# One block for cross attention and FFN attention: buffers shared with the expert weights, and FFN batch 0 projected inside the last cross batch

### What does this kernel compute?

```python
x = x + jnp.tanh(g_xattn[0]) * _L0_xattn_ref(_layernorm(x, axis=-1), ctx_2048, ctx_2048, L0_xattn_gamma)
x = x + jnp.tanh(g_ffn[0]) * _L0_ffn_ref(_layernorm(x, axis=-1), L0_ffn_ln1_w, ...)

# _L0_xattn_ref: 8 heads of 16 rows, length 256
qk = jnp.einsum('bhdq,bhdl->bhql', qh, kh) * scale
sm = jax.nn.softmax(qk, axis=-1)
ret = jnp.einsum('bhql,bhdl->bhdq', sm, vh)

# start of _L0_ffn_ref
x = rmsnorm(hidden_states, ln1_w)
q = (x @ wq).reshape(B, S, HQ, D).transpose(0, 2, 1, 3)
k = (x @ wk).reshape(B, S, HKV, D).transpose(0, 2, 1, 3)
v = (x @ wv).reshape(B, S, HKV, D).transpose(0, 2, 1, 3)
q = q * cos + rotate_half(q) * sin
k = k * cos + rotate_half(k) * sin
```

### Which lines change?

The two blocks become one, without a barrier. The large cross-attention buffers no longer have space of their own: they are views into the array that later holds the expert weights, and the FFN's small tiles get permanent space beside them. Waits on semaphores stand where the barrier was. FFN batch 0 is normalized before the last cross batch; its transposes and its chunks 0, 1 and 2 are issued by TensorE between the steps of the last cross batch. The division, the residual and the root arguments of cross batch 15 move into VectorE's stream of FFN batch 0, behind its second row maximum. Nearly all other lines of the diff are moved or indented.

```diff
-        nc.all_engine_barrier()
...
+        q_t = late[:, 1024:1024 + 2 * HQ * S].rearrange("p (u h s) -> p u h s", u=2, h=HQ)
...
+        def head_bank(b):
+            return tp_b if later(b) else pj_b[1]
...
+        q_stack = within_gu(0, 4096).bitcast(BF16).rearrange("p (j h l) -> p j h l", j=RING, h=XH)
+        k_stack = within_gu(16384, 4096).bitcast(BF16).rearrange("p (j h l) -> p j h l", j=RING, h=XH)
...
+        probs = within_gu(51200, 4096).rearrange("p (n j t l) -> p n j t l", n=4, j=2, t=2)
```

More of the change, by code:

```diff
@@ new lines, in build @@
+        islot = sb("islot", [P, 2, TOPK], I32)
+        iblank = sb("iblank", [P, 2, TOPK], I32)
+        wsum = sb("wsum", [P, 1])
+        wmax = sb("wmax", [P, 1])
+        wrec = sb("wrec", [P, 1])
+        fs = {n: sem("f_" + n) for n in (
+            "wo", "init", "pool_init", "zr", "htp", "ht", "proj", "cs", "rope", "v", "s", "max", "exp", "rinv",
+            "norm", "ptp", "pt", "otp", "ot", "y", "resid", "rstd", "xn", "rtp", "rt", "logit", "rmax", "rexp",
+            "route", "prefix", "slot", "mix", "weights", "copies", "at_blank", "sup", "ssilu", "smul", "sdown", "sout")}
@@ new lines, in build, with pe_head_transpose @@
+        logit_b, prefix_b = tp_b[:, H:H + E], tp_b[:, H + E:H + 2 * E]
+        def head_bank(b):
+            return tp_b if later(b) else pj_b[1]
+        def pe_head_transpose(pe, b):
+            pe.wait_ge(fs["zr"], b + 1)
+            if later(b):
+                pe.wait_ge(fs["ht"], 2 * b)
+            if later(b, 3):
+                pe.wait_ge(fs["slot"], 3 * b - 8)
+            for t in range(KT):
+                last = nc.tensor.transpose(head_bank(b)[:, t * P:(t + 1) * P], zr[:, t * P:(t + 1) * P], ident)
+            last.then_inc(fs["htp"], 1)
@@ new lines, in pe_project @@
+        def pe_project(pe, b, c):
+            if c == 0:
+                pe.wait_ge(fs["ht"], 2 * b + 2)
+            if c == 0 and later(b):
+                pe.wait_ge(fs["cs"], 15 * b - 3)
+            if c == 1 and later(b):
+                pe.wait_ge(fs["cs"], 15 * b)
+            if c == 2:
+                pe.wait_ge(fs["cs"], 15 * b + 3)
+            if c == 3:
+                pe.wait_ge(fs["v"], b + 1)
+            if c >= 4:
+                pe.wait_ge(fs["cs"], 15 * b + 3 * (c - 2))
+            if c == 1:
+                for t in range(KT):
+                    last = nc.tensor.matmul(pj_b[1], h_t[:, t], wv_sb[:, t], start=(t == 0), stop=(t == KT - 1))
+            else:
+                w = wk_sb if c == 0 else wq_sb
+                for j in range(GQ):
+                    at = max(c - 2, 0) * GQ * D + j * D
+                    for t in range(KT):
+                        last = nc.tensor.matmul(pj_b[c % 2][:, j * S:(j + 1) * S], w[:, t, at:at + D], h_t[:, t],
+                                                start=(t == 0), stop=(t == KT - 1))
+            last.then_inc(fs["proj"], 1)
@@ new lines, in pe_scores @@
+        def pe_scores(pe, b, u, g):
+            pe.wait_ge(fs["rope"], 5 * b + g + 2)
+            if g >= 2:
+                pe.wait_ge(fs["exp"], 16 * b + 4 * (g - 1))
+            elif later(b):
+                pe.wait_ge(fs["exp"], 16 * b - 8 + 4 * (g + 1))
+            nc.tensor.matmul(s_b[g % 2].rearrange("p (h s) -> p h s", h=GQ), ident16[:],
+                             causal16[:].unsqueeze(1).to_broadcast([P, GQ, S]), start=True, stop=False)
+            for j in range(GQ):
+                last = nc.tensor.matmul(s_b[g % 2][:, j * S:(j + 1) * S], q_t[:, u, g * GQ + j], k_t[:, u, g],
+                                        start=False, stop=(j == GQ - 1))
+            last.then_inc(fs["s"], 1)
@@ new lines, in pe_probs_transpose, with pe_weigh @@
+        def pe_probs_transpose(pe, b, g):
+            pe.wait_ge(fs["norm"], 16 * b + 4 * g + 4)
+            if g or later(b):
+                pe.wait_ge(fs["pt"], 4 * b + g)
+            for j in range(GQ):
+                last = nc.tensor.transpose(pt_b[:, j * S:(j + 1) * S], pn[:, j], ident)
+            last.then_inc(fs["ptp"], 1)
+        def pe_weigh(pe, b, u, g):
+            pe.wait_ge(fs["pt"], 4 * b + g + 1)
+            if g or later(b):
+                pe.wait_ge(fs["ot"], 4 * b + g)
+            else:
+                pe.wait_ge(xs["ret"], NB)
+            nc.tensor.matmul(o_b, v_sb[:, u, g * D:(g + 1) * D], p_t[:].rearrange("p h s -> p (h s)"),
+                             start=True, stop=True).then_inc(fs["otp"], 1)
@@ new lines, in pe_out, with pe_router_transpose @@
+        def pe_out(pe, b, lo, hi):
+            if lo == 0:
+                if later(b):
+                    pe.wait_ge(fs["resid"], 7 * b - 5)
+                else:
+                    pe.wait_ge(fs["wo"], 16)
+            pe.wait_ge(fs["ot"], 4 * b + hi // GQ)
+            for h in range(lo, hi):
+                last = nc.tensor.matmul(m_b[:, 0:H], o_t[:, h], wo_sb[:, h], start=(h == 0), stop=(h == HQ - 1))
+            if hi == HQ:
+                last.then_inc(fs["y"], 1)
+        def pe_router_transpose(pe, b, u):
+            pe.wait_ge(fs["xn"], b + 1)
+            for t in range(KT):
+                last = nc.tensor.transpose(m_b[:, H + t * P:H + (t + 1) * P], xn[:, u, 0, t * P:(t + 1) * P], ident)
+            last.then_inc(fs["rtp"], 1)
@@ new lines, in pe_logits, with pe_prefix @@
+        def pe_logits(pe, b):
+            pe.wait_ge(fs["rt"], 2 * b + 2)
+            pe.wait_ge(fs["ht"], min(2 * b + 6, 2 * NB) if isinstance(b, int) else 2 * b + 6)
+            for t in range(KT):
+                last = nc.tensor.matmul(logit_b, xf_of(b)[:, t], gate_sb[:, t], start=(t == 0), stop=(t == KT - 1))
+            last.then_inc(fs["logit"], 1)
+        def pe_prefix(pe, b):
+            pe.wait_ge(fs["route"], 8 * b + 8)
+            pe.wait_ge(fs["rexp"], b + 1)
+            nc.tensor.matmul(prefix_b, before16[:], mask16[:], start=True, stop=False)
+            nc.tensor.matmul(prefix_b, ones16[:], counts16[:], start=False, stop=True).then_inc(fs["prefix"], 1)
@@ new lines, in act_copy_scaled, with act_head_transpose, act_router_transpose @@
+        def act_copy_scaled(dst, src, w, done):
+            for t in range(KT):
+                nc.scalar.activation(dst[:, t], src[:, t * P:(t + 1) * P], ACT.Copy, scale=lnw[:, w, t:t + 1]
+                                     ).then_inc(done, 1)
+        def act_head_transpose(act, b):
+            act.wait_ge(fs["htp"], b + 1)
+            if later(b):
+                act.wait_ge(fs["proj"], 6 * b)
+            act_copy_scaled(h_t, head_bank(b), 0, fs["ht"])
+        def act_router_transpose(act, b):
+            act.wait_ge(fs["rtp"], b + 1)
+            if isinstance(b, int) and b >= STORED:
+                act.wait_ge(fs["proj"], 6 * NB)
+            elif later(b):
+                act.wait_ge(fs["logit"], b)
+                act.wait_ge(s_xd, 16 * b)
+            act_copy_scaled(xf_of(b), m_b[:, H:2 * H], 1, fs["rt"])
@@ new lines, in act_values, with act_exp @@
+        def act_values(act, b, u):
+            act.wait_ge(fs["proj"], 6 * b + 2)
+            if later(b, 2):
+                act.wait_ge(fs["otp"], 4 * b - 4)
+            nc.scalar.copy(v_sb[:, u], pj_b[1]).then_inc(fs["v"], 1)
+        def act_exp(act, b, g):
+            act.wait_ge(fs["max"], 4 * b + g + 1)
+            if g >= 2 or later(b):
+                act.wait_ge(fs["norm"], 16 * b + 4 * g - 4)
+            for j in range(GQ):
+                nc.scalar.activation(pr[:, g % 2, j], s_b[g % 2][:, j * S:(j + 1) * S], ACT.Exp,
+                                     bias=row_max[:, g % 2, j:j + 1], accum_out=sums[:, g % 2, j:j + 1]
+                                     ).then_inc(fs["exp"], 1)
@@ new lines, in act_normalize, with act_probs @@
+        def act_normalize(act, b, g):
+            act.wait_ge(fs["rinv"], 4 * b + g + 1)
+            if g or later(b):
+                act.wait_ge(fs["ptp"], 4 * b + g)
+            for j in range(GQ):
+                nc.scalar.activation(pn[:, j], pr[:, g % 2, j], ACT.Copy, scale=rsums[:, j:j + 1]
+                                     ).then_inc(fs["norm"], 1)
+        def act_probs(act, b, g):
+            act.wait_ge(fs["ptp"], 4 * b + g + 1)
+            if g or later(b):
+                act.wait_ge(fs["otp"], 4 * b + g)
+            nc.scalar.copy(p_t[:].rearrange("p h s -> p (h s)"), pt_b).then_inc(fs["pt"], 1)
@@ new lines, in pool_copies, with pool_scatter @@
+        def pool_copies(pool, b, u):
+            pool.wait_ge(fs["xn"], b + 1)
+            if later(b, 2):
+                pool.wait_ge(s_sc[u], 32 * (b - u))
+            hold_p(1)
+            nc.gpsimd.tensor_copy(xn[:, u, 1:TOPK, 0:H], xn[:, u, 0:1, 0:H].to_broadcast([P, TOPK - 1, H])
+                                  ).then_inc(fs["copies"], 1)
+        def pool_scatter(pool, b, u):
+            pool.wait_ge(fs["copies"], b + 1)
+            pool.wait_ge(fs["slot"], 3 * b + 3)
+            pool.wait_ge(fs["weights"], b + 1)
+            if later(b, 2):
```

(204 more changed lines are left out.)

2141 lines of the change are left out of this document (902 added, 1239 removed).

### What does the profiler show before the change?

How to read it: one execution, slowest core, us unless ns; L and a number is a source line. 1 busy time by engine, 2 the same in 40 slices (tenths; PEclk the granted TensorE clock), 3 DMA queues, 4 the chain that set the end, 5 groups by cost and what they waited for, 6 DMA issues and landing times.

```text
span 977.3 us, 19888 instructions
## 1 busy us (share of the span) xinstructions
PE 851.9 (87%) x5733; PEld 627.5 (64%) x5733; DVE 639.5 (65%) x1499; ACT 448.0 (46%) x1432; POOL 496.6 (51%) x679
## 2 busy tenths in 40 slices
PE   0699999996699999999999999999997899999930
PEld 0244444442588888888888888888775677777720
DVE  5477777774556788777788787788734353343337
ACT  1144433332065555566555566555573354555420
POOL 7444444410222555555555555665544366666654
PEclk9999999999889999999999999999999899999975
DMA  7766666660940111011111011111313744444446
GB/s 213 189 175 172 170 172 172 161 205 1 297 150 6 39 38 42 31 49 43 43 38 43 32 43 43 43 44 40 114 45 105 215 144 126 128 124 125 126 166 270
DMA packets 77834, 107.08 MB, mean 110 GB/s; under 512 B 11206, under 2 KB 60621, under 8 KB 77520
## 3 DMA queue, kind: packets, MB, share of 16 engines
q1 hardware_dynamic: 61248, 74.14, 27.0%
q0 software_dynamic: 10560, 24.80, 7.2%
q10 hardware_dynamic: 5968, 7.42, 2.4%
HBM read 62.73 MB, written 47.77 MB: 113 GB/s over the span
## 4 chain that ended last, share of the span: by engine, by line
PE 38%; DVE 12%; issue 10%; POOL 9%; DMA 3%; ACT 2%; POOLq 1%; DVEq 0%; SPq 0%; ACTq 0%
PE banks L719 11%; PE banks L760 11%; POOL y_rows L1591 6%; PE banks L733 5%; DVE r_sin L864 4%; PE banks L749 4%; PE banks L742 2%; POOL tick_p L616 2%; PE banks L1277 1%; ACT pn L825 1%; DVE r_cos L864 1%; DMA y_rows<-y_out,wkv_sb 1%; PE banks L730 1%; DMA wkv_sb<-x_rows 1%; DVE gu L1541 1%
## 5 line engine op out<-in xcount | busy, mean ns | idle before, releaser
L978 POOL TENSOR_TENSOR gu<-r_cos,r_sin 128x512 f32<-128x512 f32 x80 | 102.2, 1278 | 169.2 <-DVE r_sin L864 169.2
L719 PE MATMUL banks<-h_t,wq_sb 128*128 128x128 f32 x1024 | 127.6, 278 | 4.4 <-DVE r_sin L864 4.1
L719 PEld LDWEIGHTS banks<-h_t,wq_sb 128*128 128x128 f32 x1024 | 120.5, 192 | 16.8 <-DVE r_sin L864 9.2
L548 ACT ACTIVATE probs<-banks 128x1024 f32<-128x1024 f32 x64 | 65.5, 1023 | 136.7 <-PE banks L480 136.7
L326 DVE TENSOR_REDUCE negmax<-banks 128x2 f32<-128x512 f32 x128 | 84.6, 684 | 53.7 <-PE banks L445 52.0
L760 PE MATMUL banks<-wo_sb,gu 128*128 128x256 f32 x512 | 117.0, 381 | 0.0
L1591 POOL DMA_INDIRECT y_rows<-y_out,wkv_sb x96 | 95.9, 998 | 41.2 <-POOL tick_p L616 36.3
L864 DVE TENSOR_TENSOR r_sin<-banks,tab 64x512 f32<-64x512 f32 x160 | 110.1, 688 | 5.0
L1277 PE MATMUL banks<-gu,xt_t 128*128 x384 | 103.2, 392 | 0.1
L760 PEld LDWEIGHTS banks<-wo_sb,gu 128*128 128x128 f32 x512 | 94.7, 190 | 11.8 <-ACT gu L838 0.2
L816 ACT ACTIVATE pr<-banks,fnegmax 128x128 f32<-128x128 f32 x256 | 90.1, 368 | 18.5 <-DVE fnegmax L875 18.5
(11 more groups left out here) (175 smaller groups left out, 1653.0 us busy)
## 6 DMA issues: line engine op xcount, KB each, us to landing
wkv_sb<-x_rows SPq DMA_DIRECT2D x96, 129.0 KB, 2.1
x_rows<-blank SPq DMA_DIRECT2D x32, 258.0 KB, 4.7
gu<-y_rows SPq DMA_DIRECT2D x16, 512.0 KB, 10.7
q_stack<-q_dram SPq DMA_DIRECT2D x32, 192.0 KB, 3.7
k_stack<-k_dram SPq DMA_DIRECT2D x32, 192.0 KB, 4.1
dn<-in_wed SPq DMA_DIRECT2D x1, 4096.0 KB, 23.9
k_dram<-k_parts SPq DMA_DIRECT2D x48, 64.0 KB
q_dram<-q_parts SPq DMA_DIRECT2D x48, 64.0 KB
```

The lines of the kernel that those rows point to most:

```text
L548: nc.scalar.activation(probs[:, unit], t_b[unit % 2].rearrange("p j (t l) -> p j t l", t=2), ACT.Exp, scale=XD ** -0.5).then_inc(xs["exp"], 1)
L719: last = nc.tensor.matmul(pj_b[c % 2][:, j * S:(j + 1) * S], w[:, t, at:at + D], h_t[:, t], start=(t == 0), stop=(t == KT - 1))
L978: nc.gpsimd.tensor_tensor(dst.rearrange("p h s -> p (h s)"), r_cos[:], r_sin[:], ALU.add).then_inc(fs["rope"], 1)
```

### How long did it take before?

| | before |
|---|---|
| time, median of 3 (lowest to highest) | 979.86 us (979.03 to 980.05) |
| the profiled execution, its span | 979.12 us, 977.3 us |
| granted TensorE clock, mean | 0.967 |
| busy: TensorE, VectorE, ScalarE, GpSimd | 87%, 65%, 46%, 51% |
| the barrier's place in the span | 243.6 to 244.2 us |
| TensorE busy from 240 to 245 us | 0.00 us |

### Faster or slower?

Faster: a run takes 1.2% less time than it did.

The changed kernel takes 967.97 us (median of 4, 965.55 to 969.19), the kernel before 979.62 us (median of 4, 979.03 to 980.05). The ratio is 0.9879, with a 95% interval from 0.9866 to 0.9893: it is faster by about 11.7 us. The profiled execution took 968.9 us and has a span of 966.7 us, 10.6 us less than before.

What follows compares the result with a forecast made beforehand. The prediction took a serial chain at the handover from cross attention to FFN attention to bound the kernel, not an engine's busy share. Its sum was 979.9 - 12.2 + 0.7 = 968.4 us, range 963.5 to 975.

Steps and rivals of the forecast that it cites:

- a serial chain bounds the seam: Where cross attention hands over to FFN attention, a serial chain, not an engine's busy share, was said to bind the kernel.
- the inserted work lengthens the last cross batch: Last cross batch on TensorE: transposes and projections of chunks 0 to 2 add about 5.5 us, ending near 243.6.
- one more projection and three rotations with two waits: After cross attention: chunk 3 projected until 245.7, then 9.35 us of rotations and waits, ending near 255.0.
- the forecast 12.2: End of the last rotation before FFN attention goes on: near 255.0 instead of 267.28, 12.2 us less.
- the late division costs 0.7 us: VectorE's queue in FFN batch 0: batch 15's divide, residual and root arguments, about 3.5 us, charged at 0.7 us.
- The feared case of about 983 us: FFN batches 0 and 1: divide and inserted projections delay softmax, TensorE runs at low clock, near 983 us; slower 0.04.

### Why was the prediction right, and where two of its terms were off?

The main cause of the outcome: a serial chain at the seam between cross attention and FFN attention became 13.68 us shorter (from 52.11 to 38.43 us, measured from the row maxima of cross batch 14 to the normalization of FFN batch 1), and 1.36 us of that were paid back in FFN batch 0 (from there to the normalization of batch 2). Of the 13.68 us, 0.62 came with one block instead of two, the old order kept; 8.10 came when the first normalization was put ahead of the last cross batch and the division of batch 15 behind the rotations (6.21 us of earlier start, 1.74 us because the first projection then took 2.05 instead of 3.79 us); 4.96 came when the transposes and projections 0 to 2 were put inside the last cross batch. The sum is 13.68. Counted with what each step pays back in FFN batch 0, the three are worth 0.04, 6.11 and 6.17 us, 12.32 together: taking work off the chain and filling the last cross batch are worth about the same. (Each figure is from one execution, and the clock's place alone moved the first projection of batch 1 between 2.14 and 3.62 us, so a step can be off by about 1 us.) Timed, the kernel with the old order in one block took 979.79 us where the kernel before took 981.31, and the one with the projections outside took 975.09; as ratios to the kernel before these are 0.9983 and 0.9933, and the changed kernel has 0.9879.

The forecast was 968.4 us and the kernel took 967.97. Step by step:

- That a serial chain bounds the seam and not an engine's busy share: right. Busy times hardly changed (TensorE 851.9 to 850.0 us, VectorE 639.5 to 639.2), while the span fell by 10.6 us.
- That the inserted work lengthens the last cross batch by about 5.5 us: this term was mis-sized. TensorE ended cross attention at 243.39 us in a trace whose cross attention ran 1.12 us late, so at 242.27 against 238.10: 4.17 us. The inserted matmuls are busy for 6.22 us (0.44 + 1.95 + 1.88 + 1.95; the projection of the values took 1.88 where the forecast put 1.2; the kernel before already showed 1.88 for it, at 249.91 us), but they lengthen the batch by about 2 us less. Most of that are two waits of TensorE in the kernel before, 0.51 us for VectorE and 1.11 us for ScalarE's exponentials, which are filled now:

```profile
227.98 0.39 PE L476 MATMUL banks<-max_t,head_sel 24*128 24x512 bf16 x1 [0.51 <-DVE max_t L348]
...
236.16 1.07 PE L492 MATMUL banks<-probs,v_t 128*32 128x256 f32 x16 [1.11 <-ACT probs L548]
```

- That from there one more projection and three rotations with two waits between them take until the last rotation ends, 11.4 us (243.6 to 255.0): right, 11.3 us (243.39 to 254.72). The rotations stayed serial, with 1.45 us of waiting for GpSimd each.
- So the saving at this point was 13.7 us and not the forecast 12.2: nearly the whole difference is the last cross batch, which grew by 4.17 us and not by 5.5.
- That the late division costs 0.7 us in FFN batch 0: mis-sized, it was 1.36. In the kernel before, VectorE waited there for a projection that ran at the low clock until about 274.5 us; the kernel after had such a wait too, of about 2.2 us, but its 3.7 us of division, residual and root arguments (259.70 to 263.38) outlasted the projection (until 262.02) by 1.3 us. With the division moved between the first two rotations this stretch took 22.24 us instead of 24.38, and the stretch ahead of it 5.21 us more, so the late place was right by 3.07 us.
- Not foreseen: a start 1.12 us later and a tail 0.55 us longer in the profiled execution. In the five traces the row maxima of cross batch 14 stand between 214.89 and 216.29 us, and the tail takes 308.41 to 311.25 us, in an order that follows no step of the change. The late start is there before any reordered work: a load of queries for cross attention is issued at 199.96 us, where the kernel before issues it at 198.84. So these look like scatter of the single execution; that was not settled.
- The feared case of about 983 us, with TensorE at the low clock through FFN batches 0 and 1, did not come. The changed kernel has one low stretch at the seam and the kernel before has two.

That the total came within 0.5 us was partly luck, as it came closer than its terms. The two mis-sized terms have opposite signs (1.3 us too little saved, 0.7 us too little charged); the seam gained 12.32 us where 11.5 were forecast, and start and tail took 1.7 us away in the profiled execution. The timed medians differ by 11.65 us.

On the clock, the traces agree with one another. Where TensorE had waited 6.94 and 6.14 us ahead of the transposes that precede the first projection (the kernel before, and the old order in one block), the sixteen matmuls of that projection took 3.67 and 3.79 us at granted clocks of 0.52 and 0.50; where it had no such wait they took 1.95 us (inside cross attention) and 2.05 us (straight behind it) at 1.00. This agrees with the Trainium skill, "TensorE: Matmul & The Clock Gate", section "HAM oscillation — how this bites in real kernels": a wait for data (there a DMA's, here VectorE's) lets the array fall back to half clock, and the next burst of matmuls starts slow.

### What carries over to other kernels?

At a seam between two stages, write down the chain from the last work of the old stage to the first of the new one, and ask of each link whether the next stage needs it at all: here batch 0 needed nothing of the division of batch 15, and taking that off was worth 6.11 us at the seam, about as much as filling the old stage with the new stage's work (6.17 us) and far more than removing the barrier (0.04 us). Count such a step with what the next stretch pays back: up to the normalization of batch 1 alone the three look like 8.10, 4.96 and 0.62 us. In-order queues decide where a deferred link may go: the same 3.6 us of VectorE cost 5.2 us between two rotations, where they first had to wait for the end of cross attention, and 1.4 to 2.1 us behind a wait that was there anyway. Matmuls put among the steps of a stage that waits now and then lengthen it by less than their own time (4.17 us for 6.22 here), and TensorE kept its full clock through them (granted clock 1.00 from 225 to 250 us).

### What did the runs show of the hardware that was not expected?

The normalization of one FFN batch (128x256, f32) takes 0.41 us at 226.92 us in the kernel after, with GpSimd idle. The same instruction takes 1.46 us at 254.72, where GpSimd's addition of two rotation products ran from 254.77 to 256.03; in all five traces it takes 1.46 us there, and TensorE waits for it. The addition takes 1.26 us both here and at 234.86 us, where VectorE is idle, so it is VectorE that is held up; its row begins 0.05 us before the addition's and ends 0.15 us behind it. This agrees, as one of the two runs at its own length and the other does not, with the Trainium skill, "SBUF — State Buffer", section "Who interferes with whom", by which VectorE's `tensor_scalar` can enter a mode that uses the port pair it shares with GpSimd, and one of the two is then fully blocked. No run here moved the instruction away from GpSimd's work, so the cause is not shown, and that about 1 us could be had ahead of batch 1 is an estimate from these two rows. In later batches of the kernel after TensorE does not wait for this instruction.

Shorter waits on TensorE also had the low clock behind them. In the kernel with the division between the rotations, the thirty-two matmuls from 248.37 us, behind a wait of 3.86 us, took 6.41 us, where thirty-two take 3.84 us in the kernel before at 252.30 us; the granted clock was 0.68 from 245 to 250 us and 0.64 from 250 to 255. In the kernel with the projections outside, the sixteen matmuls from 269.02 us, behind a wait of 2.32 us, took 3.27 us; the granted clock was 0.96 from 265 to 270 us and 0.70 from 270 to 275. After a wait of 1.53 us in the kernel before, at 260.15 us, sixteen took 2.05 us at 1.00.
